# Output bias added to the rows by Pool in two sixteen-head attentions, and a new order for the quantised layer and the attention behind it

### What is the reference?

```python
def _L2_xattn_ref(query, key, value, Wq, bq, Wk, bk, Wv, bv, Wo, bo):    # layer 0: the same
    q, k, v = ...                            # projections with bias, 16 heads of 8
    scores = jnp.einsum('bhqd,bhkd->bhqk', q, k) / np.sqrt(HEAD_DIM)
    attn = jax.nn.softmax(scores, axis=-1)
    out = jnp.einsum('bhqk,bhkd->bhqd', attn, v)
    return out.transpose(0, 2, 1, 3).reshape(b, tq, EMBED_DIM) @ Wo.T + bo

def quant_act_uint8(x):                      # layer 1, feed-forward
    s = jnp.maximum(jnp.max(x), EPS) / 255.0
    return jnp.clip(jnp.round(x / s), 0.0, 255.0) * s, s
h = jax.nn.relu(quant_linear(x, w1, b1))     # the hidden layer has a second scale,
return quant_linear(h, w2, b2)               # from the largest value of all of h

x = x + jnp.tanh(g_xattn[0]) * _L0_xattn_ref(_layernorm(x), ctx_1024, ctx_1024, ...)
x = x + jnp.tanh(g_ffn[0]) * _L0_ffn_ref(_layernorm(x), ...)             # experts
x = x + jnp.tanh(g_xattn[1]) * _L1_xattn_ref(_layernorm(x), ctx_1024, ...)
x = x + jnp.tanh(g_ffn[1]) * _L1_ffn_ref(_layernorm(x), ...)             # quantised
x = x + jnp.tanh(g_xattn[2]) * _L2_xattn_ref(_layernorm(x), ctx_1024, ctx_1024, ...)
...
```

### What does the change do?

Four things change. The output bias, scaled by the gate, is kept once as rows in SBUF, and Pool adds it to the rows of `x` one step before the update; the three-row bias product on TensorE in each group goes. The input's largest value in the quantised layer is taken from raw rows (maximum, minus the mean, times the inverse deviation), and the last group is normalised and turned inside the first pass. The second pass takes its output products, statistics, queries and scores in another order, with the second group's queries and the scores of three batches in it. Clearings change hands: one value buffer and, in quarters, one `parts_t` buffer go to ScalarE inside the attention, and a clearing of a value buffer leaves out what is overwritten.

```diff
@@ ManyHeads, a new function
+    def add_bias(self, pool, n):
+        rows = self.x[:, GB * n:GB * n + GB, :]
+        pool.wait_ge(self.bias_kept, self.bias_count)
+        pool.wait_ge(self.xn_ready, n + 1)
+        pool.tensor_tensor(rows, rows, self.bias_rows[:].unsqueeze(1).to_broadcast([T, GB, D]), ALU.add).then_inc(self.x_biased, 1)
@@ ManyHeads.gpsimd, last in its step
+        n = self.group(s, 1, self.Y_LAG)
+        if n is not None:
+            self.add_bias(pool, n)
@@ ManyHeads.vector, before the update of x
             dve.wait_ge(self.y_made, n + 1)
+            dve.wait_ge(self.x_biased, n + 1)
@@ ManyHeads.tensor
-            pe.matmul(self.ps_y.rearrange("p b t -> p (b t)"), g["ones_bf"][0:3],
-                      self.biases.unsqueeze(1).to_broadcast([3, GB, D]), start=True, stop=True)
             for j in range(GB):
-                last = pe.matmul(self.ps_y[:, j], self.out_t[:, j], w["wo_t"], start=False, stop=True, skip_group_check=True)
+                last = pe.matmul(self.ps_y[:, j], self.out_t[:, j], w["wo_t"], start=j == 0, stop=True, skip_group_check=True)
@@ ManyHeads.clear_values
-        if self.ahead:
-            for j in range(GB):
-                last = eng.memset(self.v_aug[i][:, j], 0.0)
-        else:
-            last = eng.memset(self.v_aug[i][:], 0.0)
-        last.then_inc(self.v_clear, 1)
-        eng.wait_ge(self.v_clear, 3 * i + 1)
+        eng.memset(pairs[:, :, 16:48], 0.0).then_inc(self.v_clear, 1)
@@ Quantised.front_vector
+        n = self.at(s, 4)
+        if n is not None:
+            dve.tensor_reduce(self.seen[:, GB * n:GB * n + GB], self.x[:, GB * n:GB * n + GB, :], AX.X, ALU.max).then_inc(self.seen_ready, 1)
...
-            dve.tensor_reduce(self.seen[:, n:n + 1], self.x_t[:, GT * n:GT * n + GT], AX.X, ALU.max).then_inc(self.seen_ready, 1)
@@ Quantised.vector
+        dve.wait_ge(self.norm.ready, GROUPS)
         dve.wait_ge(self.seen_ready, GROUPS)
+        dve.tensor_tensor(self.seen[:], self.seen[:], self.norm.mv[:, :, 0], ALU.subtract).then_inc(self.seen_ready, 1)
+        dve.wait_ge(self.seen_ready, GROUPS + 1)
+        dve.tensor_tensor(self.seen[:], self.seen[:], self.norm.rstd[:], ALU.mult).then_inc(self.seen_ready, 1)
...
             if n == 1:
+                self.front_rows(dve, GROUPS - 1)
@@ second pass
+            if n == 5:
+                heads.queries_rest(dve, 0)
             if n > 0:
                 self.scaled_rows(dve, n - 1)
-            if n in (1, 4, 6):
-                self.stats(dve, {1: 0, 4: 1, 6: 2}[n])
             if n == 2:
+                self.stats(dve, 0)
+            if n == 3:
+                self.stats(dve, 1)
                 heads.normalise(dve, 0)
-            if n == 5:
-                heads.queries_rest(dve, 0)
+            if n == 6:
+                heads.normalise(dve, 1)
+        heads.row_maxima(dve, 0, 0)
         heads.row_maxima(dve, 0, 1)
+        heads.row_maxima(dve, 1, 0)
         self.scaled_rows(dve, GROUPS - 1)
-        heads.normalise(dve, 1)
+        heads.queries_rest(dve, 1)
+        heads.row_maxima(dve, 1, 1)
@@ end of the second pass on TensorE
+        outputs(6)
+        heads.turn_rows(pe, 1)
         pe.wait_ge(self.u_ready, self.UNITS)
         heads.scores(pe, 0, 0)
-        outputs(GROUPS - 1)
+        heads.queries(pe, 1)
         heads.scores(pe, 0, 1)
+        outputs(7)
+        heads.scores(pe, 1, 0)
@@ later_layers, TensorE
-                for s in range(7, a.STEPS):
-                    if s == 9:
-                        pe.wait_ge(m1.y_step, GROUPS)
-                    a.tensor(pe, s, 5 if s == 8 else None)
+                a.turn_negatives(pe, 0)
+                a.shifted(pe, 0, 0)
+                a.scores(pe, 1, 1)
+                a.scores(pe, 2, 0)
+                a.scores(pe, 2, 1)
+                pe.wait_ge(m1.y_step, GROUPS)
+                for s in range(9, a.STEPS):
+                    a.tensor(pe, s, QUERIES_AT.get(s))
@@ ScalarE
+                a.take_rows(act, 1)
+                act.wait_ge(m1.again, m1.UNITS)
+                a.clear_values_scalar(act, 1)
+                a.take_queries(act, 1)
...
+                    if 8 <= s < 12:
+                        a.clear_quarter_scalar(act, 2, s - 8)
@@ Pool
-                    if s == 9:
-                        pool.wait_ge(m1.again, m1.UNITS)
-                        a.clear_values(pool, 1)
...
-STATS_AGAIN_AT = {7: 3, 8: 4, 13: 5, 15: 6, 19: 7}
-NORM_AGAIN_AT = {10: (3, 5), 18: (5, 7), 22: (7, 8)}
+QUERIES_AT = {9: 0, 11: 9, 13: 0, 15: 13}
+CUTS_AT = {10: 0, 12: 10, 14: 0, 16: 14}
+ROWS_AT = {11: 0, 12: 0, 13: 11, 14: 12}
+STATS_AGAIN_AT = {8: 2, 10: 3, 13: 4, 17: 5, 21: 6, 24: 7}
+NORM_AGAIN_AT = {9: (2, 3), 12: (3, 4), 14: (4, 5), 18: (5, 6), 22: (6, 7), 25: (7, 8)}
```

More of the change, by code:

```diff
@@ L211, in normalise @@
             last.then_inc(self.xn_ready, 1)
[L213 to L220, removed]
-        last.then_inc(self.parts_clear[i], 1)
@@ L223, in clear_parts_scalar, with bias_tensor @@
[L223 to L229, removed]
+    def bias_tensor(self, pe, ps, made):
+        pe.matmul(ps, self.g["ones_bf"][0:3], self.biases, start=True, stop=True).then_inc(made, 1)
@@ new lines, in bias_scalar, with clear_parts @@
+    def bias_scalar(self, act, ps, made, value):
+        act.wait_ge(made, value)
+        act.activation(self.bias_rows[:], ps, ACT.Copy, scale=self.tg).then_inc(self.bias_kept, 1)
+    def add_bias(self, pool, n):
[3 more added lines that the diff above has]
+        pool.tensor_tensor(rows, rows, self.bias_rows[:].unsqueeze(1).to_broadcast([T, GB, D]), ALU.add).then_inc(self.x_biased, 1)
+    def clear_parts(self, pool, i):
+        pool.memset(self.parts_t[i][:].bitcast(F32), 0.0).then_inc(self.parts_clear[i], 1)
@@ new lines, in clear_side, with clear_parts_scalar @@
+    def clear_side(self, pool, i, side):
+        for r in range(0, self.PAIRS, 2):
+            last = pool.memset(self.parts_t[i][:, side, r:r + 2].bitcast(F32), 0.0)
+        last.then_inc(self.parts_clear[i], 1)
+    def clear_parts_scalar(self, act, i):
+        flat = self.parts_t[i][:].rearrange("p s r t -> p (s r t)").bitcast(F32)
+        act.activation(flat, self.g["ident"][:, 0:1].to_broadcast([128, 2 * self.PAIRS * GT // 2]), ACT.Copy,
+                       scale=0.0).then_inc(self.parts_clear[i], 1)
@@ new lines, in clear_quarter_scalar, with clear_values_scalar @@
+    def clear_quarter_scalar(self, act, i, quarter):
+        r = self.PAIRS // 2 * (quarter % 2)
+        flat = self.parts_t[i][:, quarter // 2, r:r + self.PAIRS // 2].rearrange("p r t -> p (r t)").bitcast(F32)
+        act.activation(flat, self.g["ident"][:, 0:1].to_broadcast([128, self.PAIRS * GT // 4]), ACT.Copy,
+                       scale=0.0).then_inc(self.parts_clear[i], 1)
+    def clear_values_scalar(self, act, i):
+        pairs = self.v_aug[i][:].rearrange("t b (p a) e -> t (b p) (a e)", a=2)
+        ones = self.g["ones_bf"][:, 0:1].unsqueeze(2).to_broadcast([128, GB * self.PAIRS, 8])
+        zeros = self.g["ident"][:, 0:1].unsqueeze(2).to_broadcast([128, GB * self.PAIRS, 32])
+        act.activation(pairs[:, :, 16:48], zeros, ACT.Copy, scale=0.0)
+        act.activation(pairs[:, :, 8:16], ones, ACT.Copy)
+        act.activation(pairs[:, :, 56:64], ones, ACT.Copy)
@@ L346, in scores, with shifted, turn_negatives @@
         last.then_inc(self.s_ready, 1)
+    def shifted(self, pe, n, half):
+        j4 = n % GB
+        pt, neg, pick = self.parts_t[n // GB % 3], self.negmax_t[n % 2], self.g["pick"]
+        if half == 0:
+            pe.wait_ge(self.neg_taken, n + 1)
+        reach(pe, self.probs_ready, 2 * n + half)
+        for j in range(4):
+            p = 4 * half + j
+            for a in range(2):
+                lo = 64 * a
+                pe.matmul(self.ps_e[:, a, j], pt[lo:lo + 64, 1, p, T * j4:T * j4 + T],
+                          pt[lo:lo + 64, 0, p, T * j4:T * j4 + T], start=True, stop=False)
+            for a in range(2):
+                lo = 64 * a
+                last = pe.matmul(self.ps_e[:, a, j], pick[lo:lo + 64, p], neg[lo:lo + 64], start=False, stop=True)
+        last.then_inc(self.e_ready, 1)
+    def turn_negatives(self, pe, n):
+        pe.wait_ge(self.negmax_ready, n + 1)
+        reach(pe, self.out_n_ready, n - 2)
+        reach(pe, self.neg_taken, n)
+        pe.transpose(self.ps_neg, self.negmax[n % self.BUFS][:].rearrange("t a r -> t (a r)"),
+                     self.g["ident_bf"][:]).then_inc(self.neg_turned, 1)
     def row_maxima(self, dve, n, half):
@@ L404, in cut_q, with negate @@
         pool.tensor_tensor(parts[:, 2], self.q_left[:], parts[:, 1], ALU.subtract).then_inc(self.q_cut, 1)
-    def gpsimd(self, pool, s):
+    def negate(self, pool, n):
+        neg, m, r = self.negmax[n % self.BUFS], self.rowmax[n % self.BUFS], self.maxrest[n % self.BUFS]
+        if n == 0:
+            pool.wait_ge(self.neg_clear, self.BUFS + 1)
+        pool.wait_ge(self.max_ready, 2 * n + 2)
```

(177 more changed lines are left out.)

72 lines of the change are left out of this document (37 added, 35 removed).

### Where does the old version spend its time?

One profiled execution on the slowest core, in us unless ns is written; L12 is line 12 of the kernel. 1 busy time (PEld: TensorE's weight loads), 2 busy tenths in 40 slices (PEclk: granted clock), 3 DMA queues, 4 the chain that ended last, 5 costly groups with the idle time before them and its releaser, 6 DMA issues.

```text
span 796.4 us, 20872 instructions
## 1 busy us (share of the span) xinstructions
PE 702.0 (88%) x7961; PEld 489.4 (61%) x7966; DVE 563.3 (71%) x1431; ACT 410.4 (52%) x748; POOL 409.0 (51%) x918
## 2 busy tenths in 40 slices
PE   6689999998999999999799787758999998598884
PEld 2366667775666666666578653535666766477663
DVE  4788777866677766666358778777888885557663
ACT  5366777664222222222276368746677676355551
POOL 6977555753003201011356477488466655478863
PEclk9799999999999999999999987869999999889997
DMA  5855333104443234433012034205323310001101
GB/s 149 217 160 191 110 105 86 45 3 108 109 107 86 50 81 109 107 71 64 14 41 67 1 99 152 72 24 147 96 82 100 101 32 2 15 14 54 54 18 37
DMA packets 64323, 63.27 MB, mean 79 GB/s; under 512 B 4625, under 2 KB 54497, under 8 KB 63969
## 3 DMA queue, kind: packets, MB, share of 16 engines
q1 hardware_dynamic: 63504, 57.99, 28.0%
q10 hardware_dynamic: 720, 3.95, 1.4%
HBM read 37.55 MB, written 5.51 MB: 54 GB/s over the span
## 4 chain that ended last, share of the span: by engine, by line
PE 25%; DVE 13%; POOL 7%; ACT 3%; issue 2%; DMA 0%; DVEq 0%; POOLq 0%; ACTq 0%
PE later_ps L548 3%; DVE n_stats L72 2%; DVE m_seen_h L1244 2%; PE later_ps L534 2%; DVE a_rowmax L352 2%; PE later_ps L344 2%; POOL n_rough L90 2%; PE later_ps L538 1%; PE later_ps L609 1%; POOL x L1845 1%; PE later_ps L318 1%; PE later_ps L572 1%; PE later_ps L2071 1%; PE later_ps L1999 1%; DVE x L1888 1%
## 5 line engine op out<-in xcount | busy, mean ns | idle before, releaser
L88 POOL TENSOR_SCALAR n_eps_var<-n_mv 128x4 f32<-128x4 f32 (+1 forms) x31 | 11.0, 355 | 198.1 <-DVE n_mv L79 183.8
L775 ACT ACTIVATE m_silu<-ps_s 128x512 f32<-128x512 f32 x64 | 38.2, 597 | 115.8 <-PE ps_e L813 114.3
L352 DVE TENSOR_REDUCE a_rowmax<-ps_s 128x8 f32<-128x1024 f32 x64 | 78.1, 1220 | 17.2 <-PE ps_s L344 16.1
L352 DVE TENSOR_REDUCE a_rowmax<-later_ps 128x8 f32<-128x1024 f32 x64 | 78.0, 1219 | 16.8 <-PE later_ps L344 15.9
L473 ACT ACTIVATE a_probs<-later_ps 128x1024 f32<-128x1024 f32 x64 | 65.7, 1026 | 28.1 <-PE later_ps L538 26.0
L736 DVE TENSOR_TENSOR m_prod<-m_silu,ps_e 128x512 f32<-128x512 f32 x64 | 43.8, 684 | 50.9 <-ACT m_silu L775 50.9
L473 ACT ACTIVATE a_probs<-ps_e 128x1024 f32<-128x1024 f32 x64 | 65.6, 1025 | 26.4 <-PE ps_e L538 23.0
L812 PE MATMUL ps_s<-m_xs,wp 128*128 128x512 f32 x128 | 66.3, 599 | 0.0
L813 PE MATMUL ps_e<-m_xs,wp 128*128 128x512 f32 x128 | 65.4, 592 | 0.0
L741 DVE TENSOR_TENSOR m_hid<-m_prod,a_parts_t 128x512 f32<-128x512 f32 x64 | 44.3, 692 | 7.0
L414 POOL TENSOR_TENSOR a_negmax<-a_zeros,a_rowmax 128x16 bf16<-128x16 f32 x64 | 14.3, 223 | 63.7 <-DVE a_rowmax L352 63.6
(11 more groups left out here) (406 smaller groups left out, 1933.1 us busy)
## 6 DMA issues: line engine op xcount, KB each, us to landing
a_parts_t<-a_q_parts SPq DMA_DIRECT2D x96, 128.0 KB, 2.6
a_parts_t<-combine SPq DMA_DIRECT2D x16, 768.0 KB, 10.1
a_parts_t<-a_k_parts SPq DMA_DIRECT2D x48, 128.0 KB, 2.7
a_parts_t<-key_parts SPq DMA_DIRECT2D x48, 128.0 KB, 3.0
a_ctx_b<-ctx_t SPq DMA_DIRECT2D x16, 256.0 KB, 3.7
a_parts_t<-combine SPq DMA_DIRECT2D x16, 256.0 KB, 4.0
a_cs<-ctx_t SPq DMA_DIRECT2D x16, 256.0 KB, 2.7
key_parts<-a_k_parts SPq DMA_DIRECT2D x6, 384.0 KB, 2.7
```

The costliest lines, as they stand in the source:

```text
L352: dve.tensor_reduce(self.rowmax[n % self.BUFS][:, :, 4 * half:4 * half + 4], self.ps_s, AX.X, ALU.max).then_inc(self.max_ready, 1)
```

### How fast was the old version?

| | before |
|---|---|
| median of 3 runs | 798.52 us (798.31 to 801.4) |
| profiled execution, its span | 798.32 us, 796.4 us |
| TensorE (PE) busy | 702.0 us (88%) |
| VectorE (DVE), ScalarE (ACT), Pool busy | 563.3 us, 410.4 us, 409.0 us |

### What was expected?

Another engine was taken to set the pace in each of three places: quantised layer's entry, fill of the third layer's attention, bias products. Gains 2 + 8.5 + 3 = 13.5 us gave 785 us, range 777 to 793.5.

### What happened to the run time?

Run time stayed within half a per cent, down by 0.31%.

The changed kernel takes 797.58 us (median of 13 runs, 793.64 to 799.73) against 799.63 us for the kernel before (13 runs, 798.31 to 801.65). The ratio is 0.9969, 95% interval [0.9955, 0.9983]: 2.5 us faster, where 13.5 were forecast. The profiled execution took 799.23 us, so its trace is one of the slower ones; the mean granted clock of the changed kernel's runs lies between 0.951 and 0.965.

The account below looks back on a forecast made before the run.

Parts of the forecast that it names:

- Gain of the fill: Start of the third layer's attention: 7.5 us lost there come back, plus 1 or 2 us from overlap; 8.5 us counted.
- Entry of the quantised layer: Step into the quantised layer: maxima from raw rows take off about 3.4 us, 1.13 us moves into first pass; net about 2.
- Bias products: Both attentions: eight products of 384 ns each leave busy TensorE, up to 4.8 us, 3 counted; Pool's additions should be hidden.
- Pool late with the negated maxima: Steady steps: Pool's sixteen additions and three more inversions delay the maxima; all exposed 20 us, 805 us; slower 0.03 overall.

### Why was the prediction wrong?

The forecast was 785 us with a range of 777 to 793.5; the kernel takes 797.58.

**The main cause: a clearing that was moved late.** The attention behind the quantised layer has three score buffers (`parts_t`), and the keys and queries of its third group go into the third one when it has been cleared. The kernel before clears it on ScalarE in one piece by 525.8 us. The changed kernel clears it in quarters, one in each of four steps of the attention, and the last is done at 550.4 us. The sync engine's queue stands 17.0 us for it and sends nothing; then come six key transfers and six query transfers, one about every 0.6 us, and TensorE, which needs the queries at 558, stands 3.51 us until 561.45. With the clearing in one piece ahead of the steps, all else as changed, the kernel took 792.31 us (ratio 0.9902 to before, against 0.9969): the late clearing costs 5.4 us. Two quarters a step, the same work within the steps, gave 0.9894; one quarter a step but a step later gave 1.0014 with a wait of 6.7 us. So it is the end of the clearing that costs, not the load on ScalarE. The prediction spoke of one clearing, that of a value buffer, as work that ScalarE has room for. The later end of the score buffer's clearing it did not price at all, and it did not ask which transfer waits for it. The Trainium skill says in "DMA: Bandwidth & Descriptors", section "Anatomy of one DMA — SWDGE (gpsimd) path", that a transfer's semaphore waits are held on the issuing sequencer, not in the DMA engines; the trace agrees, with the queue's 17.0 us. The Trainium skill, on the same page, section "Issuing engines are not separate DMA queues", calls the time to initiate a transfer usually small beside the transfer; that holds here for each one, about 0.6 us beside the 3.6 from issue to landing of the last. But twelve behind each other take from 550.40 to 557.76, 7.4 us, twice those 3.6.

**Gain of the fill (the first batches of the attention behind the quantised layer), forecast 8.5 us: 2.7 to 3.9 with the late clearing out of the way, and not in the stretch that the forecast named.** The forecast took the exponent products at 533.53 and 554.20 us of the kernel before for those of the first and the fourth batch, three steps apart, saw 7.5 us lost between them, and expected these back. They are those of the first and the fifth: the timeline of TensorE has the batches' first halves at 533.46, 539.72, 545.74, 549.38 and 554.14. Four steady steps are worth 17.6 us, so only 3.1 us were lost there. And no run got these back. The parts of the way from the second pass's first activation to the second update of `x`, from one trace each (us):

| kernel | to the first batch | first to fifth batch | fifth batch to second update | sum |
|---|---|---|---|---|
| before | 41.11 | 20.68 | 29.26 | 91.05 |
| changed | 35.03 | 22.96 | 33.35 | 91.34 |
| changed, clearing in one piece | 37.29 | 21.25 | 29.23 | 87.77 |
| changed, two quarters a step | 35.04 | 22.40 | 29.12 | 86.56 |

The gain is ahead of the first batch, 3.8 to 6.1 us, where the attention's first work overlaps the quantised layer's last outputs; for that the forecast had 1 or 2 us. The stretch from the first to the fifth batch got longer by 0.6 to 2.3 us. What holds these steps no run isolates. With the clearing in one piece the whole way is 3.3 us shorter, with two quarters a step 4.5; two groups without bias product are about 0.6 of that, so the fill is worth 2.7 and 3.9 us. That the 2.7 is near the 3.1 is chance. As changed, nothing is left: the wait and the slower products behind it took it. Pool's clearing of a value buffer did stand in the chain; what moving it was worth is not shown.

**Entry of the quantised layer, forecast 2 us: the chain held, what stands around it was larger.** The forecast took 3.4 us off the way from the last inverse deviation to the peak and gave 1.1 back in the first pass. From the last inverse deviation to the first raised rows it takes 2.0 us after the change (458.42 to 460.45) and 5.2 before (458.42 to 463.66), so 3.2 us went. Measured from the first update of `x` in the layer ahead, the raised rows come 5.6 us sooner: that layer's own loop got shorter too, from 45.1 to 41.9 us between its first and last update of `x`, and with the old entry put back (the peak from the turned rows, the last group turned ahead of the first pass) it took 45.1 again. A clearing that Pool now does before the last inversion gives 0.8 back: from the last update to the last inverse deviation it takes 5.5 us, before 4.7. But the first pass is 2.7 us longer in the trace with the clearing in one piece (31.41 against 28.69), where TensorE's granted clock is 1.00, and 4.8 us longer in the changed kernel's own trace (33.50), where it is 0.50 to 0.59 from 462 to 470 us. The last group's turning and copying, which now stand between its products, are the likely reason; with the old entry put back the pass took 29.71. So the second pass begins 82.96 us after that first update in the changed kernel's trace and 80.73 with the clearing in one piece, in the kernel before 83.74: a net of 0.8 and of 3.0 us. (The kernel before had a granted clock of 0.56 from 462 to 466 itself, so the 3.0 is not taken at one clock.) With the old entry put back the kernel took 802.72 us, 5.2 more than the changed one; by the traces 2.3 of them are not paid by the kernel before.

**Bias products, forecast 3 us: the mechanism held, the size is known only roughly.** With the product back on TensorE and Pool's additions gone, the kernel took 800.38 us, 3.5 more, with an uncertainty of about 2.5; a steady group takes 0.28 us more. The traces give less in the sum, as not every group gains: 0.4 us between the first and the eighth update of the first attention, 1.4 between the second and the eighth of the third layer's.

**Pool late with the negated maxima, the strongest way to a slower time: not seen.** In the steady stretch of the third layer's attention TensorE waits for them once, 0.5 us, and in that of the first attention twice, 0.7 us in all.

In sum, corrected: 0.8 to 3 us for the entry, 2.7 for the fill, 3.5 for the bias make 7 to 9 us, and the kernel with the early clearing is 7.8 us faster than the one before. The late clearing takes 5.4 of them back, and 2.5 are left. This agrees better than its terms are known: the bias can be anything from 1 to 6 us, and the traces hold a loss that is in none of them.

Open is that loss: the first update of `x` in the first attention comes 0.5 to 3.2 us later than in the kernel before in every profile of the changed order (67.56 to 70.20 against 67.03), against a single profile of before; no run isolates it. It is not made up in the first attention: the first update of `x` in layer 1's attention comes at 409.36 to 411.63, in the kernel before at 408.61.

### What carries over to other kernels?

Before a clearing, or any other small task, is moved into a busy stretch because an engine has room there, follow what waits for its end: here a queue, with twelve transfers behind one wait. Read the headroom of a stretch off the starts of all its batches, not off two rows of a chain that leaves most pieces out, and measure the same stretch again after the change: here the gain came from ahead of it. A lead is worth only as much as the transfers behind it come forward too: here the first batch came 4.5 us earlier, the queries of the third group did not, and at the first update of `x` the lead was gone.

### What did the runs show of the hardware?

TensorE's wait of 3.51 us for the late transfers cost more than its idle time. At 545.78 us of the changed kernel sixteen value products take 0.57 us; behind the 3.51 us of idling, at 562.89, they take 1.01, and at 566.22 again 0.57. The granted clock of 556 to 566 us is 0.83, a mean over the two levels of 1.2 and 2.4 GHz, and 1.00 in the two traces with the wait gone. The Trainium skill says in "TensorE: Matmul & The Clock Gate", section "What's actually happening", that the throttled state is the default and that activity releases it; these rows agree. Lengthening the wait from 3.5 to 6.7 us cost 5.2 us in the stretch from the second pass to the second update (3.6 by the medians of the whole kernel), and taking it away gave 3.6 to 4.8 there (5.4 to 6.0 by the medians).

The same code of the first pass took 33.5 us in three traces, with a granted clock of 0.50 to 0.59 from 462 to 470 us, and 31.41 in two, with 1.00 there. A single profile can so be 2 us off in such a stretch, which is nearly as much as the whole measured change.
